# Decoder layer with quantised weights: rounding constant by ScalarE, GpSimd steps in 512-column pieces, triangle over 128 columns, new instruction lists

## What was changed

- The weight's rounding constant becomes a square plus a constant, both on ScalarE (two passes over 1,024 columns); VectorE's floor pass is gone, six times.
- GpSimd's add, subtract and scaling of a weight chunk become two instructions of 512 columns each.
- Of the four scalings of the rounded hidden product (L1017), three move to GpSimd, at the end of its list; (0, 1) stays on VectorE.
- The mask matmul comes after the score matmuls of its bank, and covers only the 128 columns of each head that hold the triangle (for half 0 it had covered 256).
- All lists are reordered.

```diff
             def weight_round(w):
+                n, f = CHUNKS[w]
+                y, m, q = parts_of(w_y[:, w % 2]), parts_of(w_m[:, w % 2]), parts_of(wq4(n, f))
                 pool.wait_ge(w_m_ready, w + 1)
-                nc.gpsimd.tensor_tensor(w_y[:, w % 2], w_y[:, w % 2], w_m[:, w % 2], ALU.add).then_inc(w_sum, 1)
-                pool.wait_ge(w_sum, w + 1)
-                n, f = CHUNKS[w]
-                nc.gpsimd.tensor_tensor(wq4(n, f), w_y[:, w % 2], w_m[:, w % 2], ALU.subtract).then_inc(w_rounded, 1)
+                for i in range(2):
+                    nc.gpsimd.tensor_tensor(y[i], y[i], m[i], ALU.add).then_inc(w_sum, 1)
+                for i in range(2):
+                    pool.wait_ge(w_sum, 2 * w + i + 1)
+                    last = nc.gpsimd.tensor_tensor(q[i], y[i], m[i], ALU.subtract)
+                last.then_inc(w_rounded, 1)
...
+            def hidden_scale(h, j):
+                pool.wait_ge(h_clipped[h], j + 1)
+                q = h_q[:, h, j * HALF_I:(j + 1) * HALF_I]
+                nc.gpsimd.tensor_tensor(blocks_of(q), blocks_of(q), spread(h_s[:, S8, h, half_blocks(j)]), ALU.mult).then_inc(hq_done[h][j], 1)
...
             def weight_magic(w):
-                act.wait_ge(w_y_ready, w + 1)
-                nc.scalar.activation(w_m[:, w % 2], w_y[:, w % 2], ACT.Abs, scale=MAGIC).then_inc(w_m_full, 1)
+                act.wait_ge(const_step, 5)
+                act.wait_ge(w_y_ready if w < 4 else w_y_late, w + 1 if w < 4 else w - 3)
+                nc.scalar.activation(w_m[:, w % 2], w_y[:, w % 2], ACT.Square, scale=ROOT).then_inc(w_m_full, 1)
+                act.wait_ge(w_m_full, w + 1)
+                nc.scalar.activation(w_m[:, w % 2], w_m[:, w % 2], ACT.Identity, bias=base_col[:]).then_inc(w_m_ready, 1)
...
-                for ps in banks:
-                    mask_bank(ps[:], tri_neg[:, 0:n].unsqueeze(1).to_broadcast([P, per, n]))
                 pe.wait_ge(kq_ready, per * (m + 1))
...
+                for ps in banks:
+                    triangle = ps[:].rearrange("p (i n) -> p i n", n=n)[:, :, 0:P]
+                    nc.tensor.matmul(triangle, ident_b[:], tri_neg[:, 0:P].unsqueeze(1).to_broadcast([P, per, P]), start=False, stop=True).then_inc(sc_full[half], 1)
...
             # TensorE's list
+            scores(0, 0)
             spread_maxima(0)
...
+            cross(0, 3)
             transpose_x(1)
-            cross(0, 3)
             gate_up(1, 0)
...
             # VectorE's list
             softmax(0, 2)
-            weight_floor(3)
+            weight_clip(1)
             add_attention(1)
...
             select_layers(0, 3)
+            shift(2, 0)
             hidden_product(1, 0)
-            shift(2, 0)
+            x_scales(0)
             hidden_product(1, 1)
-            x_scales(0)
+            quantise_x(0)
             hidden_max(1)
-            quantise_x(0)
...
             # GpSimd's list
+            weight_scale(4)
             rstd(2, 0)
-            weight_scale(4)
             weight_scale(5)
+            hidden_scale(1, 0)
+            hidden_scale(1, 1)
+            hidden_scale(0, 0)
```

More of the change, by code:

```diff
@@ L25 @@
 NUDGE = 1.0 + 2.0 ** -22
-MAGIC, FLOOR = 15 / 16 * 2.0 ** 22, 1.125
 ROOT, BASE = 0.43 * 2.0 ** 11, 70 * 2.0 ** 16
@@ L74, in decoder_layer @@
         minus_half = sb("minus_half", [P, HALVES])
+        base_col = sb("base_col", [P, 1])
         layer_sel = sb("layer_sel", [P, HALVES, L])
@@ L193, in decoder_layer @@
         down_inv_ready = sem("down_inv_ready")
-        w_y_ready, w_m_full = sem("w_y_ready"), sem("w_m_full")
+        w_y_ready, w_y_late, w_m_full = sem("w_y_ready"), sem("w_y_late"), sem("w_m_full")
         x_y_ready = [sem(f"x{h}_y_ready") for h in range(HALVES)]
@@ L207, in decoder_layer @@
         hid_ready = [sem(f"hid{h}_ready") for h in range(HALVES)]
+        h_clipped = [sem(f"h{h}_clipped") for h in range(HALVES)]
         hq_done = [[sem(f"hq{h}_done{j}") for j in range(2)] for h in range(HALVES)]
@@ L295, in _ @@
             nc.gpsimd.memset(minus_half[:], -0.5).then_inc(const_step, 1)
-            pool.wait_ge(const_step, 4)
+            nc.gpsimd.memset(base_col[:], BASE).then_inc(const_step, 1)
+            pool.wait_ge(const_step, 5)
             nc.gpsimd.affine_select(out=ident[:], in_=ident[:], compare_op=ALU.not_equal, fill=1.0, base=0,
@@ L339, in weight_quotients, with parts_of @@
                 nb = slice(f * NB_W // 2, (f + 1) * NB_W // 2)
-                nc.gpsimd.tensor_tensor(blocks_of(w_y[:, w % 2]), blocks_of(ffn_raw[:, n, chunk(n, f)]), spread(w_s[:, n, INV, nb]), ALU.mult).then_inc(w_y_ready, 1)
+                nc.gpsimd.tensor_tensor(blocks_of(w_y[:, w % 2]), blocks_of(ffn_raw[:, n, chunk(n, f)]), spread(w_s[:, n, INV, nb]), ALU.mult).then_inc(w_y_late, 1)
+            def parts_of(ap):
+                return [ap[:, i * CHUNK // 2:(i + 1) * CHUNK // 2] for i in range(2)]
             def weight_round(w):
+                n, f = CHUNKS[w]
+                y, m, q = parts_of(w_y[:, w % 2]), parts_of(w_m[:, w % 2]), parts_of(wq4(n, f))
                 pool.wait_ge(w_m_ready, w + 1)
-                nc.gpsimd.tensor_tensor(w_y[:, w % 2], w_y[:, w % 2], w_m[:, w % 2], ALU.add).then_inc(w_sum, 1)
-                pool.wait_ge(w_sum, w + 1)
-                n, f = CHUNKS[w]
-                nc.gpsimd.tensor_tensor(wq4(n, f), w_y[:, w % 2], w_m[:, w % 2], ALU.subtract).then_inc(w_rounded, 1)
+                for i in range(2):
[4 more added lines that the diff above has]
+                last.then_inc(w_rounded, 1)
             def weight_scale(w):
@@ L352, in weight_scale @@
                 n, f = CHUNKS[w]
-                q = wq4(n, f)
-                nb = slice(f * NB_W // 2, (f + 1) * NB_W // 2)
-                nc.gpsimd.tensor_tensor(blocks_of(q), blocks_of(q), spread(w_s[:, n, S8, nb]), ALU.mult).then_inc(w_done, 1)
+                nb = NB_W // 4
+                for i, q in enumerate(parts_of(wq4(n, f))):
+                    s8 = w_s[:, n, S8, (2 * f + i) * nb:(2 * f + i + 1) * nb]
+                    last = nc.gpsimd.tensor_tensor(blocks_of(q), blocks_of(q), spread(s8), ALU.mult)
+                last.then_inc(w_done, 1)
+            def hidden_scale(h, j):
+                pool.wait_ge(h_clipped[h], j + 1)
+                q = h_q[:, h, j * HALF_I:(j + 1) * HALF_I]
+                nc.gpsimd.tensor_tensor(blocks_of(q), blocks_of(q), spread(h_s[:, S8, h, half_blocks(j)]), ALU.mult).then_inc(hq_done[h][j], 1)
             nc.gpsimd.memset(rows_f[:], 0.0).then_inc(rows_step, 1)
@@ L373, in _ @@
             find_layers()
-            attention_residual()
             product(0)
@@ L378, in _ @@
             product(3)
+            attention_residual()
             product(4)
@@ L384, in _ @@
             product(7)
+            weight_round(2)
+            weight_quotients(4)
             weight_scale(0)
-            weight_scale(1)
-            weight_round(2)
             rstd(1, 1)
             weight_round(3)
-            weight_quotients(4)
+            weight_scale(1)
             weight_round(4)
+            weight_quotients(5)
             rstd(2, 1)
@@ L394, in _ @@
             rstd(1, 0)
-            weight_quotients(5)
             weight_scale(3)
             weight_round(5)
+            weight_scale(4)
             rstd(2, 0)
-            weight_scale(4)
             weight_scale(5)
+            hidden_scale(1, 0)
+            hidden_scale(1, 1)
+            hidden_scale(0, 0)
         @block.scalar
@@ L489, in _ @@
             project(3)
+            copy_head_rows()
+            copy_scores0(0)
             project(4)
+            copy_scores0(1)
+            project(5)
             weight_magic(0)
-            project(5)
-            copy_scores0(0)
-            copy_scores0(1)
             weight_magic(1)
             project(6)
-            exp0(0)
             copy_scores1(0)
             copy_scores1(1)
+            exp0(0)
             copy_scores0(2)
-            exp0(1)
+            project(7)
             copy_scores0(3)
-            project(7)
-            exp1(0)
+            weight_magic(2)
             copy_value(0)
@@ L507, in _ @@
             copy_scores1(3)
+            exp1(0)
             exp1(1)
-            weight_magic(2)
             copy_value(1)
             exp1(2)
+            exp1(3)
+            copy_value(2)
             diagonal_exp(1)
[L513 to L516, removed]
             copy_value(3)
+            exp0(1)
             copy_attnT(1)
             copy_scores0(4)
+            copy_scores0(5)
+            exp0(2)
+            exp0(3)
             weight_magic(3)
-            copy_scores0(5)
-            exp0(3)
+            copy_scores0(6)
             normalise(1, 1, xn2[:, 1])
-            copy_scores0(6)
+            copy_scores0(7)
             copy_xn2T(1)
-            copy_scores0(7)
             exp0(4)
@@ L536, in _ @@
             copy_xn2T(0)
+            weight_magic(5)
             x_magic(1)
```

(92 more changed lines are left out.)

## The computation

```python
x = x + attn(layernorm(x))          # 16 heads of 64, scores masked to a triangle, softmax,
                                    # only the diagonal of the attention weights is used on V
x = x + xattn(layernorm(x))         # one of 32 token-selected 256x256 matrices, 8 of them live
x = x + ffn(layernorm(x))           # gate, up, silu, down, all operands quantised

def fake_quant_nvfp4(x, global_scale):        # blocks of 16 elements
    sc = jnp.clip(amax / 6.0 * global_scale, 0.0, 448.0)
    sc8 = sc.astype(jnp.float8_e4m3fn).astype(jnp.float32)
    a = jnp.clip(jnp.abs(xb) / (sc8 / global_scale), 0.0, 6.0)
    q = jnp.sign(xb) * _FP4_VALS[jnp.digitize(a, _FP4_MIDS)]   # 0 .5 1 1.5 2 3 4 6
    return (q * dq).reshape(sh)
```

## Where the time went without the edit

| | before |
|---|---|
| time, median of 3 runs | 131.81 us (131.79 to 131.83) |
| time of the profiled execution, and its span on the slowest core | 131.35 us, 129.6 us |
| span of the eight cores | 126.9 to 129.6 us |
| busy: PE, DVE, ACT, POOL | 93.7, 93.7, 49.5, 59.1 us |
| chain that ended last: PE, DVE, DMA, POOL, issue | 45%, 27%, 10%, 7%, 5% |
| PE busy in 20 to 45 us of the span | 25.00 of 25 us |
| PE and DVE busy in 92 to 108 us | 8.15 and 13.52 of 16 us |
| PE and DVE busy in 108 to 130 us | 7.82 and 16.76 of 22 us |
| mean granted TensorE clock in 20 to 45, 66 to 92, 108 to 130 us | 0.79, 0.69, 0.55 |

### Its profile

How to read it: one execution, slowest core, us unless ns; L and a number is a source line. 1 busy time by engine, 2 the same in 40 slices (tenths; PEclk the granted TensorE clock), 3 DMA queues, 4 the chain that set the end, 5 groups by cost and what they waited for, 6 DMA issues and landing times.

```text
span 129.6 us, 1264 instructions; the slowest of 8 cores (126.9 to 129.6 us)
## 1 busy us (share of the span) xinstructions
PE 93.7 (72%) x370; PEld 60.0 (46%) x370; DVE 93.7 (72%) x215; ACT 49.5 (38%) x124; POOL 59.1 (46%) x65
## 2 busy tenths in 40 slices
PE   4877539999999999989489899189985029100681
PEld 4765438858767988466233457033231002000440
DVE  0607279949998498889489697472659999999951
ACT  3013100546559749980399000241055116002520
POOL 6686200389962800398585576634077005140000
PEclk9999875888888857888866888755888855755555
DMA  4899999999200040003000000401200000412011
GB/s 101 199 305 331 311 336 336 347 304 319 114 3 0 3 81 0 0 13 73 0 0 0 0 0 0 81 0 36 45 0 0 3 0 0 81 36 45 0 43 43
DMA packets 8359, 11.62 MB, mean 90 GB/s; under 512 B 6560, under 2 KB 6816, under 8 KB 7456
## 3 DMA queue, kind: packets, MB, share of 16 engines
q1 hardware_dynamic: 8352, 11.54, 30.5%
HBM read 9.70 MB, written 0.26 MB: 77 GB/s over the span
## 4 chain that ended last, share of the span: by engine, by line
PE 45%; DVE 27%; DMA 10%; POOL 7%; issue 5%; ACT 2%; SPq 1%; DVEq 0%; POOLq 0%
PE bank L559 17%; PE bank L668 13%; DMA ffn_raw<-up_w 10%; PE bank L591 5%; PE bank L599 3%; DVE kq L916 2%; PE bank L574 2%; DVE bank L915 2%; DVE h_s L1002 2%; POOL ln_rstd L302 2%; DVE w_s L838 2%; DVE bank L892 2%; POOL w_y L345 2%; POOL ffn_raw L348 2%; DVE kq L1017 2%
## 5 line engine op out<-in xcount | busy, mean ns | idle before, releaser
L355 POOL TENSOR_TENSOR ffn_raw<-ffn_raw,w_s 128x1024 bf16<-128x1024 bf16 x6 | 13.5, 2250 | 23.9 <-DVE ffn_raw L899 23.9
L668 PE MATMUL bank<-ctx_sb,xn2T 128*128 128x512 f32 x32 | 21.4, 825 | 1.0 <-ACT xn2T L467 0.9
L559 PE MATMUL bank<-xnT,wkq_raw 128*128 128x256 f32 x64 | 18.1, 446 | 1.5 <-DMA wkq_raw<-wkq 0.8
L345 POOL TENSOR_TENSOR w_y<-w_y,w_m 128x1024 f32<-128x1024 f32 x6 | 12.8, 2126 | 8.5 <-DVE w_m L896 8.5
L559 PEld LDWEIGHTS bank<-xnT,wkq_raw 128*128 128x128 f32 x64 | 14.1, 225 | 4.8 <-DMA wkq_raw<-wkq 1.2
L331 POOL TENSOR_TENSOR kq_prod<-kq 128x256 f32<-128x256 f32 x8 | 6.8, 854 | 15.0 <-ACT kq L484 15.0
L668 PEld LDWEIGHTS bank<-ctx_sb,xn2T 128*128 128x128 f32 x32 | 7.8, 259 | 11.4 <-issue 9.8
L348 POOL TENSOR_TENSOR ffn_raw<-w_y,w_m 128x1024 bf16<-128x1024 f32 x6 | 12.8, 2128 | 0.5
L969 DVE SCALAR_TENSOR_TENSOR res<-bank,layer_sel,res 128x256 f32<-128x256 f32 x16 | 7.7, 482 | 5.5 <-PE bank L668 5.1
L838 DVE TENSOR_REDUCE w_s<-ffn_raw 128x128 f32<-128x2048 f32 x3 | 6.8, 2281 | 6.5 <-DMA ffn_raw<-gate_w 4.2
L484 ACT ACTIVATE kq<-bank 128x512 f32<-128x512 f32 x8 | 4.8, 598 | 15.7 <-PE bank L559 15.7
(11 more groups left out here) (140 smaller groups left out, 172.5 us busy)
## 6 DMA issues: line engine op xcount, KB each, us to landing
wkq_raw<-wkq SPq DMA_DIRECT2D x4, 512.0 KB, 12.5
ctx_sb<-ctx_t SPq DMA_DIRECT2D x2, 1024.0 KB, 26.8
ffn_raw<-gate_w SPq DMA_DIRECT2D x1, 1024.0 KB, 9.0
ffn_raw<-up_w SPq DMA_DIRECT2D x1, 1024.0 KB, 13.0
ffn_raw<-down_w SPq DMA_DIRECT2D x1, 1024.0 KB, 17.0
wv_raw<-wv_down SPq DMA_DIRECT2D x1, 1024.0 KB, 19.3
wo_sb<-wv_up SPq DMA_DIRECT2D x1, 1024.0 KB, 22.6
x_all<-x SPq DMA_DIRECT2D x1, 258.0 KB, 3.1
```

Of the source, the lines that this page charges most:

```text
L345: nc.gpsimd.tensor_tensor(w_y[:, w % 2], w_y[:, w % 2], w_m[:, w % 2], ALU.add).then_inc(w_sum, 1)
L355: nc.gpsimd.tensor_tensor(blocks_of(q), blocks_of(q), spread(w_s[:, n, S8, nb]), ALU.mult).then_inc(w_done, 1)
L559: m = nc.tensor.matmul(dst, w[:, c], xnT[:, c], start=(c == 0), stop=(c == EC - 1))
L668: m = nc.tensor.matmul(y_ps[h][q % 2], xn2T[:, h, c], ctx_sb[:, 2 * q:2 * q + 2, c], start=(c == 0), stop=(c == EC - 1))
```

## Measured

The edit saved 5.3% of the run time.

The kernel after takes 123.97 us (median of 4 runs, 123.51 to 124.56), the kernel before 131.80 us beside it (median of 4): the ratio is 0.947, with a 95% interval of 0.932 to 0.961. (The ratio is taken over the executions in which both dies ran alike, so it isn't the quotient of the two medians, and the profiled execution of the kernel after isn't one of them.) It is 7.8 us faster, where 3.9 us were forecast. On the chip that the experiments ran on, in a comparison of their own, it took 123.93 us (123.19 to 125.03) against 128.29 us, a ratio of 0.966 (0.956 to 0.976): the kernel after takes the same time on both, the kernel before does not.

A forecast was written before the change was run, and what follows sets the result against it. TensorE was taken to bound the first part, a VectorE and GpSimd root chain each layernorm, VectorE the tail. Terms -0.8, -0.8, -1.0, -1.9, -0.3 and +0.6 sum to -4.2 us; with 0.3 back, 127.9 us, range 126.2 to 129.8.

The forecast's parts named there:

- TensorE bounds the first part without a gap: First and longest part: TensorE was taken to set the time throughout, with the change there worth -0.8 us.
- a shorter mask: First part: eight of twelve mask matmuls shrink to 256 columns, 0.13 us each, six ahead of the first half's attention: -0.8 us.
- the earlier score matmuls: First part: said to fall, like ScalarE's second passes, into ScalarE's or TensorE's idle time; no gain counted.
- The floors off VectorE: The 0.41 us floor ahead of the first half's residual counted within that -0.8 us; another in the tail, -0.3 us.
- Half 1's residual: First half's residual: half-length GpSimd pieces and the missing floor let the addition start when TensorE is done: -0.8 us.
- Cross matmuls of half 0 ahead of the transpose: Second half: cross matmuls run before the quantised x is transposed, so the second layernorm starts earlier: -1.0 us.
- Tail: Hidden product's quantisation, bound by VectorE: three scalings leave it, -1.9 us; a floor less, -0.3; a shift moved ahead, +0.6.
- the residual's shift that moved ahead of a product: Tail: shift(2, 0) now stands ahead of a product that had filled the wait for the root: +0.6 us.
- 0.3 us back for a lower clock of a busier TensorE: Whole kernel: a busier TensorE is granted a lower clock, so 0.3 us of the gain is given back.
- The way to the other side: A root or projection stands behind longer GpSimd or ScalarE weight steps (4.3 us), twice on the path: 132.8 us; slower 0.05.

## Review

### Why the prediction was wrong

The main cause of the outcome: the first stage, from the weights' maxima to the attention weights, became 4.0 us shorter (35.65 to 31.65 us, median of the cores), half of the whole gain of 7.8 us, and the forecast had 0.8 us for it. Two parts of the change, neither of them in the forecast's sum, are shown to count there. They were put back one by one on a second chip, where the kernel after took 123.93 us. With the first score unit back behind the sixth projection, the kernel took 1.9 us more, all of it in this stage; with the weight's constant again floored on VectorE, 2.9 us more, 2.2 of them in this stage. With both put back it took 4.4 us more, but the stage of its profiled execution grew by 2.0 us only (2.4 on the shortest core). So how much of the 4.0 us the two make together isn't shown, and the rest of the new order may have a part in it. The next largest part of the gain is the hidden product's scalings: put back on VectorE they cost 2.95 us, 2.2 of them in the tail's chain.

- **TensorE bounds the first part without a gap, so only a shorter mask counts (-0.8 us).** This is the step that failed, twice. TensorE was indeed busy for all of 20 to 45 us. But just ahead of that it had stood idle for 3.45 us, waiting for the weights' maxima, and the new list puts 1.3 us of score matmuls and their mask into that wait. The forecast saw the earlier score matmuls, said that they fall into idle time, and priced them at nothing, as if work in idle time changed only the idle time: what they left was a stretch without a gap, and the first softmax starts earlier. And the term that was counted, the shorter mask, brought nothing that can be seen: with full-width masks the kernel after took 123.75 us against 123.93, and the shortest first stage of a core 31.6 us against 31.4.
- **The floors off VectorE.** Counted were the one ahead of half 1's residual and one later on. The three in the first stage have no term, which fits a stage that TensorE alone bounds. VectorE had been busy there for 20.3 of 25 us, a close second; in the kernel after VectorE sets the stage (23.8 of 25 us busy, and TensorE waits for it), and each floor that had stayed would have come off the gain. Put back, they measured 0.42, 1.31 and 0.41 us, and the stage grew by about their sum. A stage with two nearly equal limits gives its gain only when both fall; that is how we read it, and no run put the floors back into the kernel before's order.
- **Half 1's residual, -0.8 us.** The mechanism was right, the size a little large: 0.5 us. The four-column instruction that waits for GpSimd's piece went from 2.01 to 0.83 us, but a clip of 0.41 us took the floor's place. With the floors put back this stage took 0.35 us more on its shortest core (9.53 for 9.18 us).
- **Cross matmuls of half 0 ahead of the transpose, -1.0 us.** Right in direction; the stage lost 1.5 us. The gap of 0.74 us for the quantised x is gone. The rest, and 0.8 us in the stage before it, had no term. On the slowest cores TensorE sets both, and its granted clock in 66 to 92 us was 0.77 where it had been 0.69, so that a cross matmul took 795 ns where it had taken 825. No run separates that.
- **Tail, -1.6 us with its small terms.** Measured -2.0 us. Each scaling on the path is worth 0.72 us, not 0.62, so three are 2.16 us, not 1.9. That leaves about +0.2 us (27.66 less 2.16 is 25.50, and 25.68 were measured) for the residual's shift that moved ahead of a product (forecast +0.6) and the floor (forecast -0.3) together; no run tells these two apart.
- **0.3 us back for a lower clock of a busier TensorE.** It wasn't seen: TensorE was busy for less, not more (93.7 to 89.8 us), and the mean clock of the slowest core went from 0.736 to 0.757.
- **The way to the other side**, a root behind longer weight steps at 132.8 us, came in part. (The price doesn't follow from its terms: 4.3 us once on top of 127.9 us is 132.2, twice is 136.5.) On the slowest core of the first profile GpSimd waited 0.57 to 1.66 us for the variance ahead of three of the roots, and where one stood ready behind a quotient step it lost 0.3 us. But on core 0 there, and in the profile on the second chip, the chain between the two residuals ran through ScalarE's two passes (1.05 and 1.16 us), GpSimd's add, subtract and quotient, and the root, which stood ready for up to 1.6 us. The longer constant costs 0.4 us there: with one pass of ScalarE and VectorE's floor put back, this stage took 18.14 us for 18.54. On these cores, whose clock was higher (0.81 to 0.87 on average), this chain and not TensorE sets the stage.

How much of the gain shows differed between the two chips. The kernel before took 131.8 us on the first and 128.0 to 128.3 us on the second, the kernel after 124.0 and 123.9 us. The likely reason is the granted clock: the kernel before had TensorE in 45% of its chain, and its cores were granted 0.74 to 0.76 on the first chip and 0.77 to 0.87 on the second. The median span of a core went from 128.2 us (one execution) to 124.2 us with it, that of the kernel after only from 120.6 to 120.5 us. No run changed the clock alone, so this is inferred. Within a chip the kernel after does go with the clock: on the first its cores took 119.1 us at 0.84 or more and 121.3 us below 0.76, on the second 119.5 us at 0.84 or more and 120.9 us from 0.80 to 0.84 (the kernel before there 123.4 and 124.6 us; all are medians). On the second chip 16 matmuls of the output projection (L671) took 6.71 us on a core in a dip and 3.69 us on another, with VectorE waiting 2.19 us for them.

### What to carry to other kernels

- "Engine X has no gap in this stage" says that X's work in it must shrink or move out before anything is gained, not that only X's instructions matter. Look at the runner-up's busy share in the same stage (here 20.3 of 25 us), and at what the new list moves out of the stage, into a wait ahead of it.
- Independent work that is ready early belongs into the wait before a serial step; here one score unit moved into an idle wait of 3.45 us was worth 1.9 us.
- Price an instruction on a chain by the distance from the end of the one before to the start of the one behind (0.72 us here, for an instruction of 0.69 us).
- Two parts of a change that each cost a stage about 2 us when put back alone need not make 4 us together: here the stage grew by 2.0 us with both (and the whole time by 4.4). Put both back before they are added up.

### What the runs showed of the hardware

In these traces VectorE and GpSimd hold each other up, in both directions, for whole pieces. These rows of the kernel after are GpSimd's add and subtract of one chunk and VectorE's quotients of another:

```profile
35.94 2.27 POOL L353 TENSOR_TENSOR w_y<-w_y,w_m 128x512 f32<-128x512 f32 x2
...
37.03 2.25 DVE L913 SCALAR_TENSOR_TENSOR w_y<-ffn_raw,sc,w_s 128x1024 f32<-128x1024 f32 x1
38.16 3.25 POOL L356 TENSOR_TENSOR ffn_raw<-w_y,w_m 128x512 bf16<-128x512 f32 x2
```

In the kernel before all four quotients take 1.28 us, and 2.25 us here; the two subtractions take 2.26 us elsewhere and 3.25 us here. So VectorE waited about 1.0 us for the end of a GpSimd piece, and GpSimd then waited about 1.0 us for VectorE. The quotients of the kernel before show the second direction alone, as with a scaling of GpSimd's that starts inside a quotient and takes 2.90 us where others take 1.93:

```profile
41.86 1.28 DVE L892 SCALAR_TENSOR_TENSOR w_y<-ffn_raw,sc,w_s 128x1024 f32<-128x1024 f32 x1
42.02 2.90 POOL L355 TENSOR_TENSOR ffn_raw<-ffn_raw,w_s 128x1024 bf16<-128x1024 bf16 x1 [1.22 <-DVE ffn_raw L899]
```

The Trainium skill ("SBUF — State Buffer", "SBUF: two separate sides") says that the two share a pair of ports under an exclusive lock, which whichever starts first holds for its whole instruction: GpSimd against a VectorE instruction in a two-port mode, or against one with two SBUF inputs while GpSimd reads SBUF. The quotients have two such inputs, and the traces agree, in both directions. The four-column instruction has one tensor input and is held up all the same; which mode it ran in no trace tells.

The length of a GpSimd piece thus goes with what a VectorE instruction loses: the four-column instruction took up to 2.01 us with pieces of 2.12 us before, and at most 1.2 us, on all eight cores, with pieces of about 1.1 us after. The price of the halves is small: two of them take 2.27 us where the whole had taken 2.13. What that bought in time by itself was not run. The mean of the quotients, three of which lie on the path after, went up from 1.29 to 1.82 us, and GpSimd now works beside them.
